# Bounds of indirect transfers in registers, and an epsilon added by VectorE instead of GpSimd

## What was changed

The upper bounds of the indirect transfers were Python integers handed to each call. They are now put into registers of GpSimd once for each kind of transfer, and each call is given the register. In the fused stage VectorE adds epsilon to the variances in place, after it has aggregated them; GpSimd keeps only the power, which reads the variances from `mv`. The semaphore between epsilon and power now lies between the aggregation and the addition on VectorE. Both columns of `mv` are 2 wide, so the added operation is 128x2. The last norm of the expert stage keeps both operations on GpSimd.

```diff
 # fused stage, VectorE, aggregate(u)
-                ins.then_inc(mv_ready, 1)
+                ins.then_inc(var_ready, 1)
+                dve.wait_ge(var_ready, u + 1)
+                nc.vector.tensor_tensor(mv[k][:, :, 1], mv[k][:, :, 1], eps[:], ALU.add).then_inc(mv_ready, 1)
 # fused stage, GpSimd, make_rstd(u)
-                nc.gpsimd.tensor_tensor(rstd[k][:], mv[k][:, :, 1], eps[:], ALU.add).then_inc(var_ready, 1)
-                pool.wait_ge(var_ready, u + 1)
-                nc.gpsimd.tensor_tensor(rstd[k][:], rstd[k][:], power[:], ALU.pow).then_inc(rstd_ready, 1)
+                nc.gpsimd.tensor_tensor(rstd[k][:], mv[k][:, :, 1], power[:], ALU.pow).then_inc(rstd_ready, 1)
 # fused stage, GpSimd, send(m)
-                        in_=filled[n % 2][:].bitcast(U32)[:, a, j, :], in_offset=None, bounds_check=NSLOT - 1,
+                        in_=filled[n % 2][:].bitcast(U32)[:, a, j, :], in_offset=None, bounds_check=last_slot,
 ...
+            last_slot = nc.gpsimd.to_reg(NSLOT - 1)
 # expert stage, GpSimd: gather(e), add(e)
-                        bounds_check=T - 1, oob_is_err=False).then_inc(gathered[r], 16)
+                        bounds_check=last_token, oob_is_err=False).then_inc(gathered[r], 16)
 ...
-                        in_=y[e % 2][:, a, :], in_offset=None, bounds_check=T + CAP - 1, oob_is_err=True,
+                        in_=y[e % 2][:, a, :], in_offset=None, bounds_check=last_row, oob_is_err=True,
 ...
+            last_token, last_row = nc.gpsimd.to_reg(T - 1), nc.gpsimd.to_reg(T + CAP - 1)
```

## The program it belongs to

```python
x = x + layernorm(attention(layernorm(x)))     # x: 4 x 2048 x 512, f32
x = x + layernorm(moe(layernorm(x)))
# layernorm: (x - mean) / sqrt(var + 1e-5) over the last axis
# attention: 16 heads, random features: phi = exp(...) of 128 features per head,
#   out = (q_phi @ S) / max(q_phi @ sum_k, 1e-6), then @ w_out.T
# moe: 8192 tokens, 32 experts, top 4, capacity 512 per expert
#   xe[expert, position] += X        (a scatter by slot)
#   ye = (silu(xe @ W1) * (xe @ W3)) @ W2
#   out = sum over the 4 choices of ye[expert, position] * weight + shared expert
```

## The kernel as it stood

| what | value |
|---|---|
| median of 3 runs (lowest to highest) | 2135.32 us (2130.11 to 2136.4) |
| span of the profiled execution | 2130.7 us |
| busy share PE, DVE, ACT, POOL | 86%, 57%, 53%, 36% |
| fused stage, steps with slot transfers | about 990 to 1454 us |
| last slot transfer (L1260) on GpSimd begins | 1453.21 us |
| expert stage | about 1458 us to the end |
| slot transfers L1260, x256 | 301.7 us busy, mean 1179 ns; 95.2 us idle before them, 73.8 of it "issue" |
| adding transfers L1426, x128 | 203.0 us busy, mean 1586 ns; 93.5 us idle before them, 34.2 of it "issue" |
| gathers L1412, x128 | 132.8 us busy, mean 1037 ns; 42.7 us idle before them, 31.1 of it "issue" |
| GpSimd epsilon L1251 and power L1253, x66 each | 426 ns and 744 ns mean |

### Its profile

One profiled execution on the slowest core, in us unless ns is written; L12 is line 12 of the kernel. 1 busy time (PEld: TensorE's weight loads), 2 busy tenths in 40 slices (PEclk: granted clock), 3 DMA queues, 4 the chain that ended last, 5 costly groups with the idle time before them and its releaser, 6 DMA issues.

```text
span 2130.7 us, 33664 instructions
## 1 busy us (share of the span) xinstructions
PE 1825.4 (86%) x12931; PEld 890.0 (42%) x12976; DVE 1207.3 (57%) x2230; ACT 1124.4 (53%) x1371; POOL 768.8 (36%) x718
## 2 busy tenths in 40 slices
PE   8899999999978999699788887635998899997785
PEld 6444444444436788133233333312444444443332
DVE  7676667666650000158788888872444434445786
ACT  5554554555525666478677877422444444442343
POOL 0000000000000000024677788876677777761110
PEclk9999999999998999899999999857999999999997
DMA  7435353445328887568678765443789999987983
GB/s 255 150 116 197 105 182 131 149 164 183 121 97 213 209 214 191 132 166 230 186 241 234 227 206 193 159 183 100 164 194 222 244 232 243 220 150 231 330 301 138
DMA packets 188848, 405.15 MB, mean 190 GB/s; under 512 B 33812, under 2 KB 72084, under 8 KB 172064
## 3 DMA queue, kind: packets, MB, share of 16 engines
q1 hardware_dynamic: 83184, 222.41, 35.2%
q10 hardware_dynamic: 68640, 124.26, 16.7%
q0 software_dynamic: 36864, 56.32, 14.2%
HBM read 237.06 MB, written 177.08 MB: 194 GB/s over the span
## 4 chain that ended last, share of the span: by engine, by line
DVE 14%; PE 14%; DMA 10%; issue 8%; POOL 8%; ACT 4%; SPq 1%; POOLq 0%; DVEq 0%; ACTq 0%
POOL slot_dram L1260 4%; PE s_gates L1485 4%; PE s_ups L1485 3%; DMA s_rows<-rows_dram,s_slot 3%; PE s_ys L1500 3%; DMA acc_dram<-s_y,s_slot 3%; DMA s_spread<-share_dram 2%; ACT s_xT L1531 2%; PE s_turned L1462 1%; DMA den_dram<-s_den 1%; DVE s_heads L1101 1%; DVE s_stats L1651 1%; DVE s_x L1670 1%; POOL acc_dram L1426 1%; DMA s_dens<-den_dram 1%
## 5 line engine op out<-in xcount | busy, mean ns | idle before, releaser
L258 PE MATMUL s_proj<-s_xT,keep_wqkv 128*128 128x512 f16 x1536 | 341.8, 380 | 0.0
L1260 POOL DMA_INDIRECT slot_dram<-keep_filled,keep_slots x256 | 301.7, 1179 | 95.2 <-issue 73.8
L1426 POOL DMA_INDIRECT acc_dram<-s_y,s_slot x128 | 203.0, 1586 | 93.5 <-issue 34.2
L898 PE MATMUL s_y<-keep_wo,s_at_hl 128*128 128x512 f16 x768 | 191.0, 402 | 44.9 <-ACT s_z L988 44.8
L258 PEld LDWEIGHTS s_proj<-s_xT,keep_wqkv 128*128 128x128 f16 x1536 | 147.6, 98 | 183.4 <-issue 12.6
L237 PE MATMUL s_proj<-keep_wqkv,s_xT 128*128 128x512 f16 x768 | 179.5, 393 | 34.5 <-ACT s_xT L500 34.5
L1540 ACT ACTIVATE s_gate<-s_gates 128x512 f32<-128x512 f32 x96 | 57.1, 597 | 262.5 <-PE s_ups L1485 217.0
L339 POOL TENSOR_SCALAR s_rstd<-s_mv 128x4 f32<-128x4 f32 x16 | 16.0, 998 | 494.8 <-DVE s_mv L354 494.8
L1610 DVE SCALAR_TENSOR_TENSOR s_h<-s_gate,s_ups 128x512 f32<-128x512 f32 x96 | 65.9, 687 | 213.2 <-ACT s_gate L1540 213.1
L518 ACT ACTIVATE s_hl<-s_rot 128x1024 f16<-128x1024 f32 x64 | 67.6, 1057 | 221.0 <-DVE s_rot L400 220.5
L676 ACT ACTIVATE s_phi<-s_logits 128x1024 f32<-128x1024 f32 x128 | 131.0, 1023 | 85.1 <-PE s_logits L697 85.1
(11 more groups left out here) (165 smaller groups left out, 3207.4 us busy)
## 6 DMA issues: line engine op xcount, KB each, us to landing
s_x<-x_in SPq DMA_DIRECT2D x32, 1024.0 KB, 9.7
qk_dram<-s_hl ACTq DMA_DIRECT2D x32, 1024.0 KB, 5.9
keep_ahead<-qk_dram SPq DMA_DIRECT2D x48, 512.0 KB
acc_dram<-s_zero SPq DMA_DIRECT2D x17, 1024.0 KB, 11.5
v_dram<-s_v ACTq DMA_DIRECT2D x16, 1056.0 KB
s_v<-v_dram SPq DMA_DIRECT2D x16, 1056.0 KB, 10.8
s_spread<-share_dram SPq DMA_DIRECT2D x64, 256.0 KB
x_dram<-s_x ACTq DMA_DIRECT2D x16, 1024.0 KB, 5.2
```

The lines of the kernel that those rows point to most:

```text
L258: mm = nc.tensor.matmul(out[:, 512 * b:512 * b + 512], left, right, start=(c == 0 and i == 0), stop=(c == EC - 1 and i == 2))
L898: mm = nc.tensor.matmul(y[m % 2][:], at_hl[n % 2][:, s, c, a * P:(a + 1) * P], keep["wo"][:, w, c, :], start=(c == 0 and i == 0), stop=(c ...
L1260: nc.gpsimd.indirect_dma_start(out=io["slot"], out_offset=bass.IndirectOffsetOnAxis(ap=slots[n % 2][:, a * K + j:a * K + j + 1], axis=0), ...
L1426: nc.gpsimd.indirect_dma_start(out=io["acc"], out_offset=bass.IndirectOffsetOnAxis(ap=slot[e % RING][:, a, 0:1], axis=0), in_=y[e % 2][:, ...
```

## A guess before measuring

The prediction took GpSimd's issue of indirect transfers as what holds the kernel back in three stretches. It summed 8 + 6 + 6 - 3 = 17 us saved, giving 2118 us, with a range of 2100 to 2138 us.

## Measured

About level: a run takes 0.41% less time than it did.

The kernel after takes 2125.41 us, the median of 17 runs (2116.82 to 2131.3), against 2132.62 us for the kernel before (17 runs, 2128.32 to 2144.61). The ratio of the two times is put at 0.9959, 95% interval 0.9947 to 0.9970: 8.7 us faster (0.0041 times 2132.62; the two medians are 7.2 us apart). The profiled executions have spans of 2118.3 and 2130.7 us; 12.4 us is therefore more than the typical difference.

What follows compares the result with a forecast made beforehand.

Steps and rivals of the forecast that it cites:

- the tail of the fused stage: End of the fused stage: 38 slot transfers issued back to back while experts wait, 0.2 us less each, 8 us gained.
- the experts: Expert stage: adds wait for those before, about 13.5 us against TensorE's 13.1 us; faster issue counted as 6 us gained.
- The step that failed: Before each indirect transfer on GpSimd: about 0.2 of 0.30 us idle is writing the bound into a register, and goes.
- The steps of the fused stage: 1190 to 1400 us: GpSimd loses 0.30 us of epsilon and 0.8 us of gaps in each step; 6 us gained.
- VectorE's additions: About 30 earlier steps: perhaps half of VectorE's epsilon additions on its path at 0.2 us, 3 us lost.
- The rival forecast: The 0.30 us stays and all 66 VectorE additions lie on the path: 2145 us; no chance of its own given.

Runs made afterwards that it cites:

- the filler: The kernel after, with a 128x2 addition on GpSimd behind each of the 66 powers, into a tile nothing reads: 2125.41 us, ratio 0.9977 to the kernel before.

## Review

### Why the direction was right and the size half of what was forecast

The forecast was 2118 us, from 8 us in the tail of the fused stage (the slot transfers that are left when its other work is done), 6 us in its steps, 6 us in the experts, less 3 us for VectorE. The time came out at 2125.41 us, inside the range of 2100 to 2138 us; the gain was 8.7 us where 17 were summed. The forecast counted from 2135.32 us, the median of 3 runs; over 17 runs the kernel before takes 2132.62 us. The direction came out right because the instruction that was suspected, the register write, does cost time, but at another place than the one it was charged to.

**The main cause of the measured gain is the register write behind a wait.** An integer bound makes GpSimd's sequencer write a register ahead of each indirect transfer, and where there is a wait the write stands between the release and the transfer. Where GpSimd had been idle, the transfer then started 0.78 to 0.80 us behind the release, and with the bound held in a register 0.22 to 0.27 us behind it: about 0.54 us for each wait. With all bounds in registers and epsilon left on GpSimd, the kernel took 0.9975 of the time before (5.3 us less). With registers for only the 49 transfers that come first behind a wait it took 0.9969 (0.9954 to 0.9983), with registers for only the other 463 it took 1.0005 (0.9990 to 1.0019). So the registers carry 5 to 7 of the 8.7 us. The 27 starts that waited in the trace before would save at most 15 us at 0.54 us each; about a third of that arrived in the time.

**The step that failed: "I take about 0.2 us of the 0.30 to be the writing of the bound into a register".** It put the cost into the gap between transfers in a row. That gap is 0.30 us with 512 register writes and 0.30 us with 3. The sequencer runs ahead of the engine: 316 of the 512 writes are recorded while an indirect transfer occupies GpSimd. Taking away 463 writes in rows gave 1.0005 of the time, so there they cost nothing that can be measured.

**The tail, forecast at 8 us, gave nothing of its own.** 44 slot transfers are left behind the last power in both traces. They take 57.4 us before (1401.92 to 1459.29 us) and 59.6 us after (1395.01 to 1454.57 us). The tail began 7 us earlier and was not shorter. The count was off too: in the kernel before the last slot transfer begins at 1458.32 us and not at 1453.21 us, as was read before the change, and 40 transfers, not 38, start behind 1407 us.

**The steps of the fused stage, forecast at 6 us: right in direction, with the wrong half of the reason.** They were to gain from epsilon and from smaller gaps. The gaps stayed. What gained at least in part is the start behind a wait: the first slot transfers of 8 groups had waited in the trace before, and at 0.56 us each that is at most 4.5 us.

Epsilon's 28.1 us of busy time left GpSimd, but slot transfers went from 301.7 to 316.5 us and powers from 49.1 to 63.1 us, so the three together are 378.9 us before and 379.6 after. Over all eight traces the sum is 378.9 to 384.5 us in the four kernels that leave epsilon on GpSimd, and 373.7, 379.6 and 381.0 us in the three that do not: on average some 5 us less, not 28. (The kernel with the filler still has an addition in each step and is left out.) Half of the 28.1 us was not epsilon's own work: its median is 0.22 us, 14 us for 66, and 8 of them took longer than 0.30 us, up to 2.16 us. With it gone a neighbour is held up in its place: the longest power is 1.06 us before and 2.70 us after.

The lengthening goes with what VectorE does at that time. VectorE in the kernel before, then GpSimd at the same moment (start, length):

```profile
1262.89 2.26 DVE L1105 TENSOR_TENSOR s_at_hl<-s_heads,s_at_hl 128x2048 f16<-128x2048 f32 x1
1265.07 0.68 DVE L1168 TENSOR_TENSOR s_picked<-s_onehot,s_score 128x512 f32<-128x512 f32 x1
```

```profile
1263.37 2.63 POOL L1260 DMA_INDIRECT slot_dram<-keep_filled,keep_slots  x1 [0.30 <-issue]
```

and in the kernel after:

```profile
1257.51 2.29 DVE L1105 TENSOR_TENSOR s_at_hl<-s_heads,s_at_hl 128x2048 f16<-128x2048 f32 x1
1259.71 0.69 DVE L1170 TENSOR_TENSOR s_picked<-s_onehot,s_score 128x512 f32<-128x512 f32 x1
```

```profile
1257.80 2.84 POOL L1260 DMA_INDIRECT slot_dram<-keep_filled,keep_slots  x1 [0.30 <-issue]
```

A slot transfer that takes 0.97 us alone takes 2.63 and 2.84 us beside VectorE's long two-input operations. In all eight traces each slot transfer over 2.4 us (14 to 19 in a trace) overlaps one of VectorE's two kinds of 128x2048 operations with two f32 inputs, and none that overlaps neither takes over 1.55 us. Those of 1.45 to 1.6 us number 13 to 15 in the four kernels with epsilon on GpSimd and 28 to 33 in the three without (2 with the filler behind the power): when GpSimd comes earlier, other transfers meet VectorE's operations. The Trainium skill, "SBUF — State Buffer", section "Who interferes with whom", says that a VectorE instruction with two SBUF inputs contends with a GpSimd instruction that reads SBUF; these rows agree, as the transfer reads its list of slots there. That this meeting is why moving epsilon alone, with the bounds left as integers, gave nothing (1.0009) is read from the traces; no run takes VectorE's operations away.

**The experts, forecast at 6 us.** The adds were to be issued faster; each still takes 1.55 us with 0.30 us before it. What gained was their start behind the landing of the adds before. The mean length of the stage, 669.1 us with integers behind the waits and 663.2 us with registers, fits the size of 6 us, though not its reason, so that the size agrees is luck; the scatter of single traces leaves the share open.

**VectorE's additions, charged with 3 us.** With no epsilon in the fused stage at all the kernel took 0.9952 of the time before, against 0.9959 with VectorE's additions: 1.5 us that the intervals do not resolve. The rival forecast was that the 0.30 us stays and that all 66 additions, with their waits, lie on the path (2145 us). Its first half is true; its second half is refuted, as leaving the additions out would then have given some 13 us.

**What stays open.** The kernel after is 0.9959, with the registers alone 0.9975, with epsilon moved alone 1.0009; the product of the parts would be 0.9984. With an addition that nothing reads put back on GpSimd the whole change measured 0.9977. That suggests that moving epsilon is worth some 3 us once registers are in, but the intervals (0.0012 to 0.0016 to each side) do not settle it. Nor does a run tell whether the 0.54 us belongs to the register write itself or to the wait standing on the write and not on the transfer: in these kernels the two go together.

### What to carry to other kernels

In this kernel a register write of the sequencer was free in a row of transfers and cost about 0.54 us behind a wait. Look for such a cost at the releases (how long from the semaphore to the start), not in the gaps of a busy row, and move register writes out from between a wait and what it guards. Before counting busy time taken off an engine as gained, look how much of it was the operation's own work and how much was time in which it was held up: the next operation can be held up in its place.

### What the hardware showed that was not expected

- A register write is 0.03 us long on GpSimd's sequencer, but with it between the release and an indirect transfer the start came 0.53 to 0.56 us later (0.796 against 0.268 us on adds, 0.775 against 0.215 us on slot transfers).
- The 0.30 us between indirect transfers in a row does not depend on register writes: it was 0.30 us in all eight kernels.
- GpSimd's busy time in the fused stage hardly fell when 66 operations of 0.43 us on average left it (378.9 against 379.6 us; over the traces of all kernels some 5 us less).
- A slot transfer is 0.97 us alone, but 14 to 19 in each trace took 2.4 to 3.1 us, all of them beside a 128x2048 operation of VectorE with two f32 inputs; no slot transfer clear of these operations took over 1.55 us.
